# One array for cond and fc_bias, three u and z buffers, and earlier casts for group 15, in a low-rank conditioned layer

## The edit

- `cond` and `fc_bias` (repeated to 64 rows on the host) come as one array, in one load that stands ahead of the loads of group 1; before, each had its own load behind those of group 2.
- On VectorE the three steps of the bias (sum, rounded part, rest) stand before and between the two `x_lo` of group 1; before, they followed the first `x_lo` of group 2.
- In the queue, the loads of group 3 follow the bias rows of group 0 alone; the wait for the bias split still stands ahead of them. The bias rows of groups 1 and 2 come later.
- `u_hi`, `u_lo_bias`, `z1_hl` and `z1_sel` have three buffers each; the waits on `y_done` are one group looser.
- The third `z1_sel` gets its selector rows on VectorE.
- `split_u(15)` on ScalarE stands ahead of `round_z1(15)`, and `split_v(15)` on GpSimd no longer waits for VectorE.

```diff
...
-def low_rank_layer(nc, packed, wT, cond, fc_bias, out):
+UBUFS = 3
+ZBUFS = 3
+def low_rank_layer(nc, packed, wT, cond_fc_bias, out):
...
-        u_hi = [sb(f"u_hi{s}", [P, NQ, D], F32R) for s in range(2)]
-        u_lo_bias = [sb(f"u_lo_bias{s}", [P, NQ, D], F32R) for s in range(2)]
+        u_hi = [sb(f"u_hi{s}", [P, NQ, D], F32R) for s in range(UBUFS)]
+        u_lo_bias = [sb(f"u_lo_bias{s}", [P, NQ, D], F32R) for s in range(UBUFS)]
         z1_rest = [sb(f"z1_rest{s}", [P, N], F32) for s in range(2)]
-        z1_hl = [sb(f"z1_hl{s}", [P, N], F32R) for s in range(2)]
-        z1_sel = [sb(f"z1_sel{s}", [P, N], F32R) for s in range(2)]
-
-        cond_sb = sb("cond_sb", [G * QB, NQ * D], F32)
-        fc_sb = sb("fc_sb", [G * QB, D], F32)
+        z1_hl = [sb(f"z1_hl{s}", [P, N], F32R) for s in range(ZBUFS)]
+        z1_sel = [sb(f"z1_sel{s}", [P, N], F32R) for s in range(ZBUFS)]
+
+        cond_fc = sb("cond_fc", [G * QB, (NQ + 1) * D], F32)
...
                 for half in range(2):
                     at = QR + half * QB
-                    sp.dma_start(f32(flat(u_lo_bias[g % 2][at:at + QB, :, :])),
-                                 f32(bias_hl[QB * g:QB * (g + 1), half, :])).then_inc(bias_rows[g % 2], 16)
+                    sp.dma_start(f32(flat(u_lo_bias[g % UBUFS][at:at + QB, :, :])),
+                                 f32(bias_hl[QB * g:QB * (g + 1), half, :])).then_inc(bias_rows[g % UBUFS], 16)
...
                 sp.dma_start(w_raw[:, c, :], wT[:, c, :]).then_inc(w_landed[c], 16)
             load_piece(0, "v")
+            sp.dma_start(cond_fc[:, :], cond_fc_bias).then_inc(cond_landed, 16)
             for g in (1, 2):
                 for piece in ("x0", "x1", "v"):
                     load_piece(g, piece)
-            sp.dma_start(cond_sb[:, :], cond).then_inc(cond_landed, 16)
-            sp.dma_start(fc_sb[:, :], fc_bias[None, :].to_broadcast([G * QB, D])).then_inc(fc_landed, 16)
             for g in range(2):
                 load_piece(g, "u")
             sp.wait_ge(bias_lo_ready, 1)
-            for g in range(2):
-                load_bias_rows(g)
+            load_bias_rows(0)
             for piece in ("x0", "x1", "v"):
                 load_piece(3, piece)
+            load_bias_rows(1)
             for g in (2, 3):
                 load_piece(g, "u")
+            load_bias_rows(2)
             for g in range(EARLY, LOOKAHEAD):
                 load(g)
 
             for g in range(G - 2):
                 if EARLY <= g + LOOKAHEAD < G:
                     load(g + LOOKAHEAD)
-                if g + 2 < G:
+                if g + UBUFS < G:
                     sp.wait_ge(y_done, g + 1)
-                    load_bias_rows(g + 2)
+                    load_bias_rows(g + UBUFS)
...
             def split_v(g):
                 pool.wait_ge(v_hi_ready, g + 1)
-                if g >= EARLY:
+                if EARLY <= g < LAST:
...
-                nc.gpsimd.tensor_tensor(flat(u_lo_bias[g % 2][0:QR, :, :]), u_of(g)[0:QR, :],
-                                        flat(f32(u_hi[g % 2][0:QR, :, :])), ALU.subtract).then_inc(u_lo_ready, 1)
+                nc.gpsimd.tensor_tensor(flat(u_lo_bias[g % UBUFS][0:QR, :, :]), u_of(g)[0:QR, :],
+                                        flat(f32(u_hi[g % UBUFS][0:QR, :, :])), ALU.subtract).then_inc(u_lo_ready, 1)
...
                 if g < EARLY:
                     act.wait_ge(early[g]["u"], 16)
-                if g >= 2:
-                    act.wait_ge(y_done, g - 1)
-                nc.scalar.copy(flat(u_hi[g % 2][:, :, :]), u_of(g)).then_inc(u_hi_ready, 1)
+                if g >= UBUFS:
+                    act.wait_ge(y_done, g - UBUFS + 1)
+                nc.scalar.copy(flat(u_hi[g % UBUFS][:, :, :]), u_of(g)).then_inc(u_hi_ready, 1)
 
             def round_z1(g):
                 act.wait_ge(z1_masked, g + 1)
-                if g >= 2:
-                    act.wait_ge(y_done, g - 1)
-                nc.scalar.copy(z1_hl[g % 2][0:QR, :], pz[g % 2][0:QR, :]).then_inc(z1_hi_ready, 1)
+                if g >= ZBUFS:
+                    act.wait_ge(y_done, g - ZBUFS + 1)
+                nc.scalar.copy(z1_hl[g % ZBUFS][0:QR, :], pz[g % 2][0:QR, :]).then_inc(z1_hi_ready, 1)
                 act.wait_ge(z1_hi_ready, g + 1)
-                nc.scalar.copy(z1_sel[g % 2][0:QR, :], f32(z1_hl[g % 2][0:QR, :])).then_inc(z1_sel_ready, 1)
+                nc.scalar.copy(z1_sel[g % ZBUFS][0:QR, :], f32(z1_hl[g % ZBUFS][0:QR, :])).then_inc(z1_sel_ready, 1)
...
             round_z1(3)
             split_u(3)
-            for g in range(4, LAST):
+            for g in range(4, LAST - 1):
                 split_x(g + 1)
                 split_v(g + 1)
                 gelu(g - 2)
                 split_u(g)
                 round_z1(g)
+            split_x(LAST)
+            split_v(LAST)
+            gelu(LAST - 3)
+            split_u(LAST - 1)
+            round_z1(LAST - 1)
+            split_u(LAST)
             round_z1(LAST)
             gelu(LAST - 2)
-            split_u(LAST)
...
                                         ALU.mult).then_inc(z1_masked, 1)
             def split_z1(g):
-                s = g % 2
                 dve.wait_ge(z1_hi_ready, g + 1)
-                nc.vector.tensor_tensor(z1_rest[s][QR:P, :], pz[s][0:QR, :], f32(z1_hl[s][0:QR, :]),
+                nc.vector.tensor_tensor(z1_rest[g % 2][QR:P, :], pz[g % 2][0:QR, :], f32(z1_hl[g % ZBUFS][0:QR, :]),
                                         ALU.subtract).then_inc(z1_rest_ready, 1)
                 dve.wait_ge(z1_rest_ready, g + 1)
-                nc.vector.tensor_tensor(z1_hl[s][QR:P, :], z1_rest[s][QR:P, :], pz[s][QR:P, :],
+                nc.vector.tensor_tensor(z1_hl[g % ZBUFS][QR:P, :], z1_rest[g % 2][QR:P, :], pz[g % 2][QR:P, :],
                                         ALU.add).then_inc(z1_split, 1)
+
+            def selector_rows(s):
+                nc.vector.tensor_copy(
+                    z1_sel[s][QR:QR + BIAS_ROWS, :].rearrange("p (q b f) -> p q b f", q=NQ, f=F),
+                    row4[QR:QR + BIAS_ROWS, :].unsqueeze(1).unsqueeze(3).to_broadcast([BIAS_ROWS, NQ, QB, F])
+                ).then_inc(last_sel_rows, 1)
...
             nc.vector.tensor_copy(x_hi[0][:, 0, :], x_of(0)[:, 0:N]).then_inc(first_x_hi, 1)
             split_x_chunk(0, 0)
+            selector_rows(ZBUFS - 1)
             split_x_chunk(0, 1)
-            for c in range(C):
-                split_x_chunk(1, c)
+            dve.wait_ge(cond_landed, 16)
+            nc.vector.tensor_tensor(bias[:, :].rearrange("p (q d) -> p q d", q=NQ),
+                                    cond_fc[:, 0:NQ * D].rearrange("p (q d) -> p q d", q=NQ),
+                                    cond_fc[:, NQ * D:].unsqueeze(1).to_broadcast([G * QB, NQ, D]),
+                                    ALU.add).then_inc(bias_ready, 1)
+            dve.wait_ge(bias_ready, 1)
+            nc.vector.tensor_copy(bias_hl[:, 0, :], bias[:, :]).then_inc(bias_hi_ready, 1)
+            split_x_chunk(1, 0)
+            dve.wait_ge(bias_hi_ready, 1)
+            nc.vector.tensor_tensor(bias_hl[:, 1, :], bias[:, :], f32(bias_hl[:, 0, :]),
+                                    ALU.subtract).then_inc(bias_lo_ready, 1)
+            split_x_chunk(1, 1)
             dve.wait_ge(mask_ready, 1)
             mask_z1(0)
             split_x_chunk(2, 0)
-            dve.wait_ge(cond_landed, 16)
-            dve.wait_ge(fc_landed, 16)
-            nc.vector.tensor_tensor(bias[:, :].rearrange("p (q d) -> p q d", q=NQ),
-                                    cond_sb[:, :].rearrange("p (q d) -> p q d", q=NQ),
-                                    fc_sb[:, :].unsqueeze(1).to_broadcast([G * QB, NQ, D]),
-                                    ALU.add).then_inc(bias_ready, 1)
-            dve.wait_ge(bias_ready, 1)
-            nc.vector.tensor_copy(bias_hl[:, 0, :], bias[:, :]).then_inc(bias_hi_ready, 1)
-            dve.wait_ge(bias_hi_ready, 1)
-            nc.vector.tensor_tensor(bias_hl[:, 1, :], bias[:, :], f32(bias_hl[:, 0, :]),
-                                    ALU.subtract).then_inc(bias_lo_ready, 1)
...
-                pe.wait_ge(bias_rows[g % 2], 32 * (g // 2 + 1))
+                pe.wait_ge(bias_rows[g % UBUFS], 32 * (g // UBUFS + 1))
...
             main_chunked(2)
             pe.wait_ge(sel_rows, 2)
+            pe.wait_ge(last_sel_rows, 1)
...
+    fc_rows = np.broadcast_to(np.asarray(L0_cond_fc_bias), (G * QB, D))
     arrays = {
         "packed": np.ascontiguousarray(np.concatenate([xT, v, np.concatenate([u, u], 1)], 2)),
         "wT": np.ascontiguousarray(np.asarray(L0_cond_W).reshape(D, C, P).transpose(2, 1, 0)),
-        "cond": np.ascontiguousarray(cond),
-        "fc_bias": np.ascontiguousarray(np.asarray(L0_cond_fc_bias)),
+        "cond_fc_bias": np.ascontiguousarray(np.concatenate([cond, fc_rows], 1)),
...
```

(10 more changed lines are left out.)

## What the kernel has to compute

```python
inch = x.shape[-1]                                               # 256
r = v.shape[-1]                                                  # 16
z1 = jnp.einsum('bfi,bir->bfr', x, v[:, 0]) / inch
z = jnp.einsum('bfr,bor->bfo', z1, u[:, 0]) / r
y = jnp.einsum('bfi,oi->bfo', x, W) + fc_bias + z + b            # b = cond
return x + gelu(y)                                               # exact gelu, float32
```

## Where the time went without the edit

| | before |
|---|---|
| median of 3 runs | 100.72 us (100.71 to 101.58) |
| the profiled execution, own time | 101.04 us |
| its span in the profile | 99.3 us |
| TensorE matmul busy | 84.0 us (85%) |
| VectorE busy | 76.2 us (77%) |
| ScalarE busy | 65.6 us (66%) |
| GpSimd busy | 39.1 us (39%) |
| mean granted TensorE clock | 0.943 of full speed |
| DMA moved | 23.89 MB, mean 241 GB/s |

### One profiled run, no edit

How to read it: one execution, slowest core, us unless ns; L and a number is a source line. 1 busy time by engine, 2 the same in 40 slices (tenths; PEclk the granted TensorE clock), 3 DMA queues, 4 the chain that set the end, 5 groups by cost and what they waited for, 6 DMA issues and landing times.

```text
span 99.3 us, 1442 instructions
## 1 busy us (share of the span) xinstructions
PE 84.0 (85%) x473; PEld 72.0 (73%) x473; DVE 76.2 (77%) x95; ACT 65.6 (66%) x106; POOL 39.1 (39%) x47
## 2 busy tenths in 40 slices
PE   5889996560599798799999999999999999599470
PEld 3556884550598586689898898989898989489360
DVE  3524689404746967999999999999999999975960
ACT  5146750027659089879797979788797979709640
POOL 5525593007501615625436270817254361700500
PEclk9999999955559999999999999999999999999997
DMA  2889900089999388097988989898989825050295
GB/s 48 256 264 371 226 24 0 13 262 340 372 373 304 162 252 336 30 338 316 289 320 268 374 294 313 330 331 349 315 324 298 365 83 214 7 218 7 91 374 172
DMA packets 7624, 23.89 MB, mean 241 GB/s; under 512 B 960, under 2 KB 2304, under 8 KB 7616
## 3 DMA queue, kind: packets, MB, share of 16 engines
q1 hardware_dynamic: 7616, 23.79, 68.6%
HBM read 15.14 MB, written 8.39 MB: 237 GB/s over the span
## 4 chain that ended last, share of the span: by engine, by line
DVE 56%; DMA 9%; ACT 9%; SPq 9%; PE 6%; issue 5%; POOL 1%; ACTq 0%; DVEq 0%; POOLq 0%
DVE x_lo L369 15%; DVE raw L374 14%; DVE pz L384 8%; DVE z_rest L391 8%; DVE z_hl L394 8%; DMA fc_sb<-fc_bias 6%; SPq L149 5%; DMA raw<-packed 4%; PE py L487 3%; SPq L158 3%; ACT z_hl L310 2%; ACT x_hi L297 2%; ACT py L317 2%; ACT u_hi L304 2%; DVE bias_hl L426 2%
## 5 line engine op out<-in xcount | busy, mean ns | idle before, releaser
L487 PE MATMUL py<-x_hi,w_hi 128*128 128x512 f32 (+1 forms) x68 | 25.6, 391 | 0.8 <-ACT w_hi L272 0.8
L232 POOL TENSOR_TENSOR v_hl<-raw,v_hl 128x256 fp32r<-128x256 f32 x16 | 12.4, 778 | 33.0 <-DVE x_lo L369 31.9
L487 PE MATMUL py<-x_lo,w_hi 128*128 128x512 f32 (+1 forms) x68 | 25.1, 384 | 0.0
L487 PE MATMUL py<-x_hi,w_lo 128*128 128x512 f32 (+1 forms) x68 | 24.7, 377 | 0.0
L237 POOL TENSOR_TENSOR u_lo_bias<-raw,u_hi 64x512 fp32r<-64x512 f32 x16 | 20.8, 1299 | 9.1 <-ACT u_hi L304 9.1
L478 PE MATMUL pz<-x_hi,v_hl 128*128 128x256 f32 x64 | 17.5, 302 | 2.2 <-POOL v_hl L232 2.1
L310 ACT CAST z_hl<-pz 64x512 fp32r<-64x512 f32 x16 | 9.3, 581 | 14.1 <-DVE pz L384 11.4
L374 DVE TENSOR_TENSOR raw<-py,raw 128x1024 f32<-128x1024 f32 x14 | 17.0, 1216 | 0.8 <-ACT py L317 0.7
L369 DVE TENSOR_TENSOR x_lo<-raw,x_hi 128x1024 fp32r<-128x1024 f32 x12 | 15.0, 1246 | 3.3 <-ACT x_hi L297 3.0
L478 PE MATMUL pz<-x_lo,v_hl 128*128 128x256 f32 x64 | 17.3, 299 | 0.0
L527 PE MATMUL py<-z_hl,u_hi 128*128 128x256 f32 x64 | 11.3, 296 | 6.6 <-DVE z_hl L394 4.9
(11 more groups left out here) (36 smaller groups left out, 85.3 us busy)
## 6 DMA issues: line engine op xcount, KB each, us to landing
raw<-packed SPq DMA_DIRECT2D x12, 896.0 KB, 7.1
outT<-raw SPq DMA_DIRECT2D x14, 512.0 KB, 3.6
raw<-packed SPq DMA_DIRECT2D x12, 256.0 KB, 4.8
raw<-packed SPq DMA_DIRECT2D x4, 128.0 KB, 4.8
u_lo_bias<-bias_hl SPq DMA_DIRECT2D x32, 8.0 KB
outT<-raw SPq DMA_DIRECT2D x2, 256.0 KB, 2.5
outT<-raw SPq DMA_DIRECT2D x4, 128.0 KB, 2.4
w_raw<-wT SPq DMA_DIRECT2D x2, 128.0 KB, 3.4
```

The source lines that it names most:

```text
L232: nc.gpsimd.tensor_tensor(v_hl[g % 2][:, :, 1, :], v_of(g).rearrange("p (a r) -> p a r", r=QR), f32(v_hl[g % 2][:, :, 0, :]), ALU.subtract ...
L487: return nc.tensor.matmul(y, w[:, c, o * P:(o + 1) * P], x[g % 2][:, c, cols], start=(c, n) == (0, 0), stop=False, skip_group_check=True)
```

## Measured

Run time went down by 7.6%.

| | before | after |
|---|---|---|
| median | 100.81 us | 93.17 us (92.77 to 93.86, 4 runs) |
| ratio to before | | 0.9245, 95% interval 0.9176 to 0.9313 |
| profiled execution, own time and span | 101.04, 99.3 us | 92.97, 91.3 us |
| mean granted TensorE clock | 0.943 | 0.989 |

The kernel is 7.6 us faster; the forecast was 94.4 (93.0 to 97.0).

The account below looks back on a forecast made before the run. VectorE and TensorE were taken as nearly fully busy in between, with reachable idle time only in head and tail: 4.9 + 1.6 = 6.5 us off 100.7 gives 94.2, stated as 94.4 us since the head may give some back, range 93.0 to 97.0.

Parts of the forecast that it names:

- the head: Start of the kernel, ScalarE idle until x of group 3: that group could come 5.2 us earlier, taken as 4.9 us.
- the tail: Groups 13 to 15 at the end: third z buffer and earlier cast of u let TensorE's second half start sooner, 1.6 us.
- the middle: Stretch between the head and the tail, VectorE busy 38.88 and TensorE 39.55 of 40 us: no gain expected.
- The step in the queue: Load queue ahead of group 3: two bias-row issues instead of four (2.64 us for four) bring 1.3 us.
- The landing of the array: Start of the kernel: the joined bias array, loaded ahead of group 1, lands at about 8.5 us.
- The length of the split: VectorE's bias split, with group 1's x_lo work between its steps, ends at about 12.4 us.
- The giving back: Group 1: bias steps push its second x_lo back about 3 us, delaying TensorE 1.5 to 2 us, mostly inside old idle time.
- The extra buffers should bring nothing: Between the head and the tail: a group's work stays the same, so extra buffers of u and z gain nothing.
- The way to slower: Groups 3 to 5: group 1's delays keep TensorE's clock low, about 2.8 us each, end at 102.5; over 1% slower 0.02.

## Afterwards

### Why the prediction was right, and where its steps were off

The forecast was 94.4 us (93.0 to 97.0), 6.5 us less, and 93.17 was measured. The place was right, the size of the head and the net of the tail were not. In the two traces the head gave 7.55 us instead of 4.9 and the tail, to the end of the span, 0.45 instead of 1.6; the two errors offset each other in part, and 93.17 is only 0.17 us inside the range, so the number owes something to luck.

**Main cause: SyncE issues all loads in program order, and the loads of group 3 and everything behind them stood behind a wait for the bias split (the three VectorE steps that add `cond` and `fc_bias` and split the sum).** The split ended at 16.29 us before and at 10.50 after, mostly because its input lands at about 7.8 instead of 12.7; x of group 4 is cast at 21.93 instead of 29.48, and that 7.55 us passes unchanged through the middle, the next 54.14 us up to x_lo of group 15. With the array's load and the bias steps put back alone, only 1.9 of the 7.6 us were left (99.17 us, ratio 0.9815 against 0.9245).

**The head was taken as 4.9 us and gave 7.55.** The step in the queue was right: two issues of bias rows instead of four ahead of group 3, 1.3 us forecast, 1.29 measured. Mis-sized were:
- The landing of the array: 8.5 was forecast; the first bias step, the sum, starts at 7.82.
- The length of the split. Its end was put at 12.4, 3.9 us after the landing, which is near the durations of before; it took 2.68. Before, both of its last two steps ran beside GpSimd: the rest took 1.65 us beside the split of u (14.29 to 15.75), and the cast 0.85. After the change the cast takes 0.42 with GpSimd idle beside it, and the rest 0.68, as GpSimd starts its split of v only behind it (10.08 against 9.82); now it is GpSimd's instruction that takes longer, 1.03 us instead of 0.74. The Trainium skill, on the page "SBUF — State Buffer", section "Who interferes with whom", says that a VectorE instruction with two SBUF inputs and a GpSimd instruction that reads SBUF exclude each other, and that the second to issue waits. The trace agrees: 15.75 + 0.68 is 16.43, near the 16.29 seen for the rest before, and 10.50 + 0.74 is 11.24, near the 11.11 at which GpSimd ends after.
- The giving back. The bias steps were to push group 1's second x_lo back by about 3 us, TensorE was to lose 1.5 to 2 us by it, and the forecast took off 0.3 us. That x_lo ended 1.4 us later (11.65 against 10.27), and TensorE's main work of group 2 starts at 13.69 in both traces. Instead 0.57 us more was won, mostly because ScalarE waits no more for v of group 3 (0.54 us before).

**"The extra buffers should bring nothing" was wrong.** For the middle it held: 54.14 us before and after. But a third `u_lo_bias` lets SyncE send the bias rows of group 2 ahead of the load of group 4, and in the trace after the change that load lands 4.64 us after its issue. With the same rows behind the loads of groups 4 and 5, and all three buffers kept, it took 7.37 us and the kernel 94.70 us, 1.5 us more. With two buffers and the old tail it was 95.69 us. The order is not all of it: with the array's load and the bias steps put back, the same load behind the same rows took 7.13 us in the one execution profiled, and why is open. Moving only group 3's loads ahead of the wait showed from the other side that the load of group 4 counts: group 3 came 7.7 us earlier, group 4 stayed behind the wait, and the kernel took 99.26 us.

**The tail was taken as 1.6 us; the engines gained 1.57, and 1.12 of it was given back.** The span ends 3.46 us after the last add instead of 2.34. Half is SyncE's issue queue, whose last store issue ends 0.94 instead of 0.36 us behind the last add; the rest is a longer way from there to the end. Leaving out the store of group 13 took off only 0.4 us of the span. With the moved casts undone and the buffers kept, the time from x_lo of group 15 to the end of the span was the same (15.22 against 15.23 us). The step that failed is to count the tail up to the last add.

**The way to slower** was that delays in group 1 keep TensorE at the lower clock into the main work of groups 3 to 5, at an estimated 2.8 us a group. It did not come: granted 1.00 from 20 to 30 us, 0.50 before. But the mechanism is real. When group 4 landed late, TensorE idled 2.98 us, the granted clock was 0.50 (1.2 GHz) from 29 to 32 us, ScalarE waited for it 1.9 us in six pieces, and the middle took 0.47 us longer. The z and main matmuls of the one group that ran there took 5.53 us instead of 3.71, 1.8 us more, while the clock rose again within them. The Trainium skill, on the page "TensorE: Matmul & The Clock Gate", section "What's actually happening", says that the throttled clock is the default state and activity releases it; these rows agree (0.50 behind the idle time, 1.00 again from 35 us on), and the 1.87 us of idle after the change left the clock at full.

### What to carry to other kernels

A wait in an in-order load queue holds every load behind it: follow it past the first one, as an early group 3 brought 2.1 us while group 4 was held, and the whole change, with the bias split ending 5.8 us earlier, 7.6. Durations read beside a busy GpSimd need not hold once the work is moved to another place. Count a tail to the last landing: here the last stores were issued about 0.55 us apart, and adds that came closer together than that won nothing.

### What the runs showed that I had not expected

- A 896 KB load issued 1.1 us later landed 1.6 us earlier (16.84 + 4.64 against 15.73 + 7.37 us), when the two issues of the bias rows of group 2 (1.2 us) stood between it and the last piece of group 3. Over the nine profiled executions it took 4.63, 4.64 and 5.23 us with those issues in between, 6.84 to 7.78 us in five without them (7.1 in the kernel before), but also 7.13 us in a fourth with them, the one with the array late again. So the order helped in most executions and is no guarantee. It is worth a run of its own; why is open.
- GpSimd's split of v of group 15, let loose from its wait on VectorE, ran beside VectorE's x_lo and took 1.81 us instead of 0.72 (76.07 to 77.88), so the first matmul of z of group 15 came only 0.3 us earlier against the rest (78.13, and 85.97 - 7.55 = 78.42).
